# Softmax of squared differences: keys moved into partitions, squares and the row minimum kept in PSUM

## What was changed

Differences are formed a second time with keys in partitions and queries along the row (`across`, 8 matmuls of 128 columns a batch). ScalarE squares them in place in PSUM; TensorE then adds minus the least square of each query (`less_least`, 8 matmuls of 128 columns accumulating on the same banks), and ScalarE's exponential of two 512-column halves writes P already turned. The first form of the differences stays, and VectorE takes its least absolute value straight from PSUM; for each two batches it squares these leasts and splits them into a high and a low part, TensorE turns them, and ScalarE copies them out. The transposes of P and the copies after them go. The two sets of four norm operations per quad move from VectorE to ScalarE, as activations with a scale and a bias.

```diff
@@ tensor engine @@
-            def turn_and_attend(n):
...
-                    for h in range(NH):
-                        last = nc.tensor.transpose(ps[:, 5 + h // 4, T * (h % 4):T * (h % 4) + T],
-                                                   sq[n % 3][:, T * h:T * h + T], eye_sb[:])
-                    last.then_inc(s_ptp, 1)
...
+            def turn_least(p):
+                pe.wait_ge(s_mp, p + 1)
+                nc.tensor.transpose(ps[0:64, 3, 0:T], mp[:, :, :, :].rearrange("p k c h -> p (k c h)"),
+                                    eye_sb[:]).then_inc(s_mt, 1)
+            def across(n):
+                q, k = n // 4, n % 4
+                g = slice(32 * k, 32 * k + 32)
+                pe.wait_ge(s_kx, q + 1)
+                for c in range(2):
+                    need(pe, s_p, 2 * n - 1 + c)
+                    for h in range(4 * c, 4 * c + 4):
+                        m = nc.tensor.matmul(ps[:, 5 + c, T * (h % 4):T * (h % 4) + T], kx[q % 2][g, T * h:T * h + T],
+                                             qs[q % 2][g, :], start=(h % 4 == 0), stop=(h % 4 == 3))
+                    m.then_inc(s_ac, 1)
+            def less_least(n):
+                g = slice(32 * (n % 2), 32 * (n % 2) + 16)
+                pe.wait_ge(s_mr, n // 2 + 1)
+                for c in range(2):
+                    pe.wait_ge(s_sq, 2 * n + 1 + c)
+                    for h in range(4 * c, 4 * c + 4):
+                        m = nc.tensor.matmul(ps[:, 5 + c, T * (h % 4):T * (h % 4) + T], sel[g, h, :], mr[n // 2 % 2][g, :],
+                                             start=False, stop=(h % 4 == 3), skip_group_check=True)
+                    m.then_inc(s_ls, 1)
...
             for n in STEPS_OF_ATTENTION:
+                pair(across, n, 0)
                 pair(distances, n, 2)
-                if 0 <= n <= NB:
-                    turn_and_attend(n)
+                pair(less_least, n, 0)
+                pair(attend, n, -1)
...
+                odd(turn_least, n)
@@ scalar engine @@
+            def tokens_normed(q):
...
+                for k in range(4):
+                    m = nc.scalar.activation(xn[q % 2][:, k, :], h0q[q % 2][:, k, :], ACT.Identity,
+                                             bias=hs[:, q % 2, 2, k:k + 1], scale=r1[:, 0, 1, k:k + 1])
+                m.then_inc(s_xn, 1)
...
             def square(n):
-                act.wait_ge(s_d, n + 1)
-                need(act, s_ptp, n - 2)
-                nc.scalar.activation(sq[n % 3][:], ps[:, 3:5, :].rearrange("p a n -> p (a n)"),
-                                     ACT.Square, scale=1.0 / HD ** 0.25).then_inc(s_sq, 1)
+                for c in range(2):
+                    act.wait_ge(s_ac, 2 * n + 1 + c)
+                    nc.scalar.activation(ps[:, 5 + c, :], ps[:, 5 + c, :], ACT.Square,
+                                         scale=1.0 / HD ** 0.25).then_inc(s_sq, 1)
...
             def exponentials(n):
-                act.wait_ge(s_mn, n + 1)
-                for h in range(NH):
-                    v = sq[n % 3][:, T * h:T * h + T]
-                    m = nc.scalar.activation(v, v, ACT.Exp, bias=mn[:, n % 3, h:h + 1], scale=-1.0)
-                m.then_inc(s_p, 1)
-
-            def turned(n):
...
                 need(act, s_o, n - 1)
-                nc.scalar.activation(pt[n % 2][:, 0:512], ps[:, 5, :], ACT.Copy).then_inc(s_pta, 1)
-                if n % 2 == 0:
-                    nc.scalar.activation(pt[n % 2][:, 512:1024], ps[:, 6, :], ACT.Copy).then_inc(s_pta, 1)
+                for c in range(2):
+                    act.wait_ge(s_ls, 2 * n + 1 + c)
+                    nc.scalar.activation(pt[n % 2][:, 512 * c:512 * c + 512], ps[:, 5 + c, :], ACT.Exp,
+                                         scale=-1.0).then_inc(s_p, 1)
...
-                pair(square, n, 2)
+                pair(square, n, 0)
...
-                pair(exponentials, n, 1)
-                pair(turned, n, 0)
+                pair(exponentials, n, 0)
+                odd(least_rows, n)
                 quad(numerators, n, -4)
+                front(tokens_normed, n, 'norms')
+                back(rows_normed, n, 'norms')
@@ vector engine @@
             def nearest(n):
-                dve.wait_ge(s_sq, n + 1)
-                need(dve, s_p, n - 2)
-                V_.tensor_reduce(mn[:, n % 3, :], sq[n % 3][:].rearrange("p (h s) -> p h s", s=T), AX.X, ALU.min).then_inc(s_mn, 1)
...
+                dve.wait_ge(s_d, n + 1)
+                V_.tensor_reduce(mn[:, n % 2, :], ps[:, 3:5, :].rearrange("p a (h s) -> p (a h) s", s=T), AX.X, ALU.min,
+                                 apply_absolute_value=True).then_inc(s_mn, 1)
+            def least_squares(p):
+                dve.wait_ge(s_mn, 2 * p + 2)
+                link(V_.scalar_tensor_tensor(mf[:], mn[:], 1.0 / HD ** 0.5, mn[:], ALU.mult, ALU.mult))
+                need(dve, s_mt, p)
+                link(V_.tensor_copy(mp[:, :, 0, :].bitcast(fr), mf[:]))
+                V_.tensor_tensor(mp[:, :, 1, :], mf[:], mp[:, :, 0, :], ALU.subtract).then_inc(s_mp, 1)
...
             def second_norms(q):
                 inverse_roots(q, 1, 1)
-                need(dve, s_sent, q - 2)
-                for k in range(4):
-                    m = V_.tensor_scalar(pay[q % 3][:, k, 0, 0:E], h1[:, 4 * q + k, :], mv[:, 1, k, 0:1], r1[:, 1, 0, k:k + 1],
-                                         ALU.subtract, ALU.mult)
-                m.then_inc(s_x3, 1)
+                V_.scalar_tensor_tensor(shift[:], mv[:, 1, :, 0], -1.0, r1[:, 1, 0, :], ALU.mult, ALU.mult).then_inc(s_shift, 1)
...
-                front(queries_keys, n, 'keys')
...
                 front(first_norms, n, 'norms')
                 front(posterior, n, 'product')
+                front(queries_keys, n, 'keys')
                 front(first_moments, n, 'moments')
```

More of the change, by code:

```diff
@@ L165, in tower @@
         stage = [sb(f"stage{k}", [128, F]) for k in range(2)]
-        x1 = [sb(f"x1{k}", [T, 4, T]) for k in range(2)]
+        sel = sb("sel", [64, NH, T], mybir.dt.float32r)
         xn = [sb(f"xn{k}", [T, 4, T]) for k in range(2)]
@@ L175, in tower @@
         x3t = sb("x3t", [128, 512])
-        sq = [sb(f"sq{k}", [128, 1024]) for k in range(3)]
+        sq = [sb(f"sq{k}", [128, 1024]) for k in range(2)]
+        mr = [sb(f"mr{k}", [64, T], mybir.dt.float32r) for k in range(2)]
         both_pt = sb("pt", [128, 2048])
@@ L197, in tower @@
         nwt = sb("nwt", [128, 2, 4])
-        hs = sb("hs", [128, 2, 2, 4])
-        mn = sb("mn", [128, 3, NH])
+        hs = sb("hs", [128, 2, 3, 4])
+        shift = sb("shift", [128, 4])
+        mn = sb("mn", [128, 2, NH])
+        mf = sb("mf", [128, 2, NH])
+        mp = sb("mp", [128, 2, 4, NH])
         lg2 = sb("lg2", [128, 4, NX])
@@ L298, in tower @@
         s_d = sem("s_d")
+        s_mn = sem("s_mn")
+        s_mp = sem("s_mp")
+        s_mt = sem("s_mt")
+        s_mr = sem("s_mr")
+        s_ac = sem("s_ac")
         s_sq = sem("s_sq")
-        s_mn = sem("s_mn")
+        s_ls = sem("s_ls")
         s_p = sem("s_p")
-        s_ptp = sem("s_ptp")
-        s_pta = sem("s_pta")
-        s_ptd = sem("s_ptd")
         s_o = sem("s_o")
@@ L311, in tower @@
         s_h1 = sem("s_h1")
+        s_shift = sem("s_shift")
         s_x3 = sem("s_x3")
@@ L449, in back, with odd @@
                 piece(BACK[at].index(n))
[L451 to L457, removed]
+        def odd(piece, n):
+            if n % 2 and 0 <= (n + 1) // 2 < NB // 2:
+                piece((n + 1) // 2)
         def at_tile(k):
@@ L603, in load_weights @@
                 kind, e = c // NX, c % NX
-                need(sp, s_sq, c - 3)
+                need(sp, s_sq, 2 * (c - 3))
                 sp.dma_start((wup, vup)[kind][:, e, :], (w_up, v_up)[kind][e]).then_inc(s_wu, 16)
@@ L755, in distances @@
                 pe.wait_ge(s_kx, q + 1)
-                need(pe, s_sq, n)
+                need(pe, s_mn, n)
+                need(pe, s_mr, n // 2)
                 for c in range(2):
@@ new lines, in attend @@
+            def attend(n):
+                q, k = n // 4, n % 4
+                pe.wait_ge(s_p, 2 * n + 2)
+                pe.wait_ge(s_va, q + 1)
+                if k == 0:
+                    need(pe, s_num, 2 * q)
+                if k == 3:
+                    need(pe, s_h1, q)
+                for h in [*range(0, NH, 2), *range(1, NH, 2)]:
+                    bank, at = (1, 0) if k == 3 else (7, T + T * k)
+                    nc.tensor.matmul(ps[16 * (h - h % 2):16 * (h - h % 2) + 32, bank, at:at + T],
+                                     va[q % 2][:, k, h, :], pt[n % 2][:, T * h:T * h + T],
+                                     start=(k in (0, 3) and h % 2 == 0), stop=(k == 3 and h % 2 == 1))
+                for h in [*range(0, NH, 2), *range(1, NH, 2)]:
+                    m = nc.tensor.matmul(ps[16 * (h - h % 2):16 * (h - h % 2) + 32, 7, 0:T],
```

(75 more changed lines are left out.)

## The computation

```python
xn = _layernorm(input1)
xh = xn.reshape(B, T, H, d)
Q = jnp.einsum('bthd,hd->bht', xh, Wq)
K = jnp.einsum('bthd,hd->bht', xh, Wk)
V = jnp.einsum('bthd,hde->bhte', xh, Wv)
A = -(Q[:, :, :, None] - K[:, :, None, :]) ** 2
P = jax.nn.softmax(A / d ** 0.5, axis=-1)
O = jnp.einsum('bhts,bhse->bhte', P, V)
head_result = O.transpose(0, 2, 1, 3).reshape(B, T, E)
return head_result @ Wm + input1
```

## Where the time went without the edit

| what | value |
|---|---|
| measured time, median of 3 runs | 621.52 us (618.83 to 622.29) |
| span of the profiled execution | 642.8 us |
| TensorE matmul busy | 373.1 us (58%), 3595 instructions |
| TensorE weight load busy | 326.1 us (51%) |
| VectorE busy | 448.4 us (70%), 1539 instructions |
| ScalarE busy | 394.3 us (61%), 1176 instructions |
| GpSimd busy | 303.5 us (47%), 478 instructions |

### Profiler output for the unedited kernel

One profiled execution on the slowest core, in us unless ns is written; L12 is line 12 of the kernel. 1 busy time (PEld: TensorE's weight loads), 2 busy tenths in 40 slices (PEclk: granted clock), 3 DMA queues, 4 the chain that ended last, 5 costly groups with the idle time before them and its releaser, 6 DMA issues.

```text
span 642.8 us, 14076 instructions
## 1 busy us (share of the span) xinstructions
PE 373.1 (58%) x3595; PEld 326.1 (51%) x3595; DVE 448.4 (70%) x1539; ACT 394.3 (61%) x1176; POOL 303.5 (47%) x478
## 2 busy tenths in 40 slices
PE   3300000000004787877797767998888789999990
PEld 2200000000002565665566557887887789988990
DVE  4499999999957679899977745667656234343662
ACT  3266666665724888898888925556544446555650
POOL 1097979797923112132365440343454545444331
PEclk9999999999999988888888879899999989999996
DMA  5279855141664333352010010111222221214544
GB/s 113 48 143 179 150 109 106 21 87 35 150 153 130 101 116 116 113 150 73 18 35 27 30 47 14 34 48 43 52 59 64 72 58 56 59 53 117 150 131 114
DMA packets 113292, 54.26 MB, mean 84 GB/s; under 512 B 57102, under 2 KB 108942, under 8 KB 113061
## 3 DMA queue, kind: packets, MB, share of 16 engines
q1 hardware_dynamic: 103758, 43.49, 29.0%
q0 software_dynamic: 4320, 8.47, 4.0%
q10 hardware_dynamic: 5136, 1.41, 1.0%
HBM read 29.61 MB, written 24.19 MB: 84 GB/s over the span
## 4 chain that ended last, share of the span: by engine, by line
PE 34%; DVE 27%; issue 12%; ACT 10%; POOL 5%; DMA 5%; another core or an unknown queue 2%; SPq 1%; ACTq 1%; DVEq 1%; POOLq 0%
PE ps L859 18%; PE ps L869 7%; DVE D L1392 5%; POOL D L1213 3%; ACT sq L1071 3%; DVE D L1380 3%; DVE D L1402 2%; DVE ps L1371 2%; PE ps L781 2%; DMA D<-in_tok_x 2%; DVE mn L1525 2%; POOL D L1205 1%; PE ps L791 1%; PE ps L787 1%
## 5 line engine op out<-in xcount | busy, mean ns | idle before, releaser
L859 PE MATMUL ps<-xcol,wspace 128*128 128x128 f32 x1136 | 144.1, 281 | 20.5 <-ACT xcol L1103 15.9
L859 PEld LDWEIGHTS ps<-xcol,wspace 128*128 128x128 f32 x1136 | 134.7, 194 | 25.0 <-ACT xcol L1103 19.0
L1732 DVE TENSOR_TENSOR sq<-sq,ps 128x512 f32<-128x512 f32 x71 | 48.8, 687 | 86.9 <-PE ps L859 43.5
L1253 POOL DMA_INDIRECT xd_dram<-pay,slot x64 | 62.5, 977 | 94.2 <-ACT sq L1109 66.6
L1292 POOL DMA_INDIRECT y_dram<-ybuf,dest x71 | 69.9, 984 | 74.3 <-ACT ybuf L1117 49.5
L1213 POOL TENSOR_TENSOR D<-D 128x256 f32<-128x256 f32 x130 | 95.0, 733 | 0.0
L731 PE MATMUL ps<-zdiag,ones_f 32*128 32x32 f32 x2 | 0.6, 405 | 160.9 <-DVE zdiag L1448 160.9
L731 PEld LDWEIGHTS ps<-zdiag,ones_f 32*128 32x128 f32 x2 | 0.5, 304 | 161.2 <-DVE zdiag L1448 161.2
L1071 ACT ACTIVATE sq<-sq,mn 128x128 f32<-128x128 f32 x256 | 78.0, 393 | 0.0
L869 PE MATMUL ps<-wdn,sq 128*128 x568 | 77.0, 280 | 1.7 <-ACT ybuf L1117 1.6
L1109 ACT ACTIVATE sq<-ps 128x512 f32<-128x512 f32 x71 | 42.3, 596 | 52.6 <-PE ps L859 52.5
(11 more groups left out here) (223 smaller groups left out, 816.1 us busy)
## 6 DMA issues: line engine op xcount, KB each, us to landing
stage<-xd_dram SPq DMA_DIRECT2D x71, 65.0 KB
D<-th_dram SPq DMA_DIRECT2D x14, 208.0 KB, 5.0
g_dram<-D SPq DMA_DIRECT2D x14, 208.0 KB, 4.6
x_dram<-D SPq DMA_DIRECT2D x14, 208.0 KB, 4.7
wspace<-in_w_up SPq DMA_DIRECT2D x8, 256.0 KB, 3.9
wspace<-in_v_up SPq DMA_DIRECT2D x8, 256.0 KB, 4.8
wdn<-in_w_down SPq DMA_DIRECT2D x8, 256.0 KB, 5.1
out<-thf SPq DMA_DIRECT2D x8, 256.0 KB
```

The lines of the kernel that those rows point to most:

```text
L859: m = nc.tensor.matmul(ps[:, 3 + half, T * n:T * n + T], w[:, T * n:T * n + T], xcol[c % 2], start=True, stop=True)
L1253: pool.indirect_dma_start(xd_dram, bass.IndirectOffsetOnAxis(slot[:, q, j, k:k + 1], 0), pay[q % 3][:, k, j, :], None).then_inc(s_sc[2 * k ...
L1732: V_.tensor_tensor(hid[c % 2], act_up[c % 2], ps[:, 4, :], ALU.mult).then_inc(s_hid, 1)
```

## Forecast, written ahead of the run

No engine alone bound the old 5.1 us step; TensorE would now, 4.2 - 1.1 + 2.2 + 0.05 = 5.3 us, 5.4 with gaps. 0.3 us times 32 is about 10 us slower: 631 us, range 603 to 660.

## On the chip

New time over old: 1.0986, so slower.

The changed kernel takes 682.09 us (median; 678.31 to 685.47), against 621.78 us before. The ratio is 1.0986, 95% interval 1.0951 to 1.102. That is 60 us slower where 10 were forecast, and outside the range of 603 to 660.

What follows compares the result with a forecast made beforehand.

Steps and rivals of the forecast that it cites:

- TensorE's work for one batch: Attention stage: 4.2 us before, less 1.1 for transposes, plus 2.2 for new matmuls and 0.05, makes 5.3 us a step.
- The price of 1.1 us for a new group of eight matmuls: Attention stage, TensorE: eight matmuls of 128 moving columns with own weight loads take 1.1 us, two groups 2.2 us.
- 5.4 were forecast: Attention stage: TensorE's 5.3 us plus few gaps gives a 5.4 us step against 5.1 before.
- The strongest way to the other side: Attention stage: TensorE without pauses holds full clock, 4.8 us a step, end near 610 us; faster had chance 0.35.
- The waits of the new chain: Attention loop of difference, square, less the least, exponential in one pair of banks: few gaps, 5.3 to 5.4 us.
- bookkeeping term: ScalarE, attention stage: the eight norm operations per quad take back about 0.5 us a pair of its relief.
- 0.65 us a batch forecast: VectorE, attention stage: loses about 0.9 us a pair and gains 0.25 us of tiny chained operations.
- 1.6 forecast: ScalarE, attention stage: near 2.1 us less a pair, of which the norms take back about 0.5 us.
- The rival in which 128 moving columns of fp32r take several passes: TensorE, attention stage: each group of eight takes 1.8 us, end near 655 us; no chance of its own given.

## Looking back

### Why the prediction was wrong

**The main cause is TensorE's clock.** The change puts sixteen matmuls per batch on TensorE that contract over only 32 or 16 of the array's 128 rows. With them TensorE sets the pace of the attention stage and runs at a granted clock of 0.60 to 0.63 from 280 to 440 us, where the kernel before had 0.87 to 0.93 from 280 to 400 us. With the matmuls of the differences and of the least square spread over all 128 rows, zeros in the others, and no fewer instructions or columns, the kernel took 644.5 us instead of 682.1, at a clock of 0.83 instead of 0.61 between 260 and 360 us: 37.6 of the 60 us lost hang on how these matmuls use the array. With sixteen such matmuls of 32 rows added to the kernel before, and its own chain kept, it took 675.6 us instead of 621.1 at a clock of 0.77 instead of 0.89, though TensorE was busier; this time holds the added work too.

**The forecast took the clock of the kernel before as given.** This is the step that failed: TensorE's work for one batch was put at 5.3 us, and that sum held a clock near 0.9 (its base of 4.2 us is a little high, as 15.2 busy us of 20 make 3.9 us in a step of 5.1). The price of 1.1 us for a new group of eight matmuls was right at the full clock: the trace has 1.07 us. At the lower level the same group takes 1.93 us, and the other matmuls of the step grow as well: two groups of sixteen records that take 0.64 and 0.62 us at the full clock take 1.08 us each. From the first to the last group with keys in partitions, 31 intervals, the changed kernel takes 222.7 us, 7.2 us a batch, where 5.4 were forecast.

**The strongest way to the other side was the reverse of what happened.** It held that a TensorE without pauses keeps the full clock, as in the expert stage, and put the end near 610 us. In the attention stage it is busy for 4.00 us of 4.00 at a clock of 0.50, again and again. The Trainium skill, in "TensorE: Matmul & The Clock Gate", section "HAM oscillation — how this bites in real kernels", explains a fall of the clock by idle gaps between bursts of matmuls. The trace of the kernel before fits that: TensorE was busy for only 1.51 us between 314 and 318 us, and the clock was 0.50 in the next 4 us. The changed kernel does not: with the norms back on VectorE its pauses shrank from 15 to 4 us in 120, and from 320 to 360 us it was busy for 40.00 of 40 us at 0.50. Here the measurement decides.

**The waits of the new chain were priced too low.** The forecast allowed 0.1 us a batch for the loop of difference, square, less the least and exponential in one pair of banks. With all rows in use, where the clock hides it least, a batch took 6.1 us (188.6 us in 31 intervals). Between 240 and 360 us TensorE was idle for a fifth of the time, and 19.7 us of that stand ahead of the matmuls that add the least square, ended by ScalarE's square. About 18 batches pass there, so by this estimate TensorE worked 5.3 us a batch and was idle for 1.4 us. That kernel is 23.4 us slower than the one before. Taking the eight matmuls of the least square out of it gave back 22.4 us, work and waits together.

**The norms were taken for a bookkeeping term.** The forecast put 0.5 us a batch on ScalarE, which has room. Four of them took 1.64 us, so the eight of a quad come to about 0.8 us a batch. But ScalarE works in order, and a run of 1.64 us of norms stands ahead of a square that TensorE waits for. With the norms back on VectorE the kernel took 671.4 us, 10.7 us less. The parts told here, the rows, the waits and the norms, were measured one at a time in different surroundings, and are not a sum.

**What held.** VectorE's busy time fell from 448.4 to 429.3 us, near the 0.65 us a batch forecast. ScalarE's fell from 394.3 to 368.3 us, 0.8 us a batch, about half of the 1.6 forecast. That TensorE would become the bound was forecast too. The rival in which 128 moving columns of fp32r take several passes did not happen: a group of eight took 1.07 us at the full clock, and the 1.93 us are the clock. The forecast gave this rival 1.8 us a group and an end near 655 us, but that does not follow from its own price: 1.4 us a batch more is 45 us in 32 batches, about 676 us. So a price near what the lower clock made of a group stood in the forecast, but for another reason and added up wrongly.

**What stays open.** Using all rows also puts every such matmul in the same place of the array, where the changed kernel moves among groups of 32 partitions from batch to batch. The rows that were filled hold zeros, and the two matmuls of 512 columns were filled as well. No run separates the number of rows from these. Nor is it shown why the kernel before with sixteen such matmuls added kept a clock of 1.00 from 364 to 384 us, busy all the time, and fell again after it.

### What to carry to other kernels

When a change moves work to TensorE, price it at both clock levels, and look at how many of the array's rows the new matmuls use: with such matmuls on 16 or 32 rows in its stream, TensorE ran at half clock here for most of the stage, though it was hardly idle. Padding the contraction to 128 rows with zeros left a group of eight at 1.08 us at the full clock and gave back 37.6 us. A higher clock was worth something only where TensorE set the pace; with the least square left out, 0.72 and 0.83 gave the same 621 to 622 us. Small operations moved to an engine with room still cost when they stand, in its fixed order, ahead of what a loop waits for. Hold the clock column of a profile against the duration of one kind of matmul: ahead of 258 us it read 1.00 here while a group of eight took 1.94 us and not 1.07.

### What the runs showed of the hardware

- A matmul's row count hardly changes what it takes. With the full clock a weight load of 128 columns took 181 ns at the least with 32 rows and 186 ns with 128, and a matmul 267 and 272 ns. The Trainium skill, in "TensorE: Matmul & The Clock Gate", section "LDWEIGHTS (loading the stationary operand)", says that a load goes by its columns and not by its rows; by that rule, the trace agrees.
- Filling the rows with zeros raised the clock: 0.61 against 0.83 between 260 and 360 us, for the same count of matmuls and columns. The number of rows, their place in the array and the zeros are not told apart.
- Twice the passes on few rows do not raise it: in full fp32 the clock was 0.50 in 360 to 400 and in 440 to 480 us at 100% busy, and the kernel took 775.1 us. A matmul of 128 columns is then two records, and a group of eight took 1.94 us at the upper level and 3.6 us at the lower.
- ScalarE squares a PSUM bank of 128 x 512 in place in 0.53 to 0.59 us (1.05 us for two in a row), no slower than the expert stage's square of as much from PSUM to SBUF (0.60 us).
